# Half the products in the norm sums, and another order of parts in a fused attention and feed-forward kernel

## The chip, the cores and the metric

The kernel runs on one core of a Trainium2 chip. The metric is the device time of one execution in microseconds. TensorE (PE) multiplies, VectorE (DVE), ScalarE (ACT) and GpSimd (POOL) do the elementwise work, and SyncE (SP) issues the transfers. Each engine works through its own instructions in order and waits on counting semaphores.

## The reference

The input is x, 2048 tokens of 128 features. After a layer norm xn, the result is x + attention(xn) + stack(xn).

- The first attention is linear, with 8 heads of 16, rotary tables, a depthwise convolution of five taps over V, and a gate.
- The stack has six layers. Each is an attention over windows of 32 tokens (16 heads of 64), and then a gated feed-forward part.

```python
def attn_layer(x, Wqkv, qs, ksc, Wo):           # x is shifted by a token in half of its features
    q, k, v = ...                               # x @ Wqkv, 16 heads of 64
    q = l2norm(q) * qs
    k = l2norm(k) * ksc
    q = q * cos * scale + rotate_half(q) * sin * scale
    k = k * cos / scale + rotate_half(k) * sin / scale
    return local_attention(q, k, v) @ Wo        # softmax over this window of 32 and the one before
def ffn_layer(x, g, bln, W1, b1, W2, b2):
    a, gate = split((layernorm(x) * g + bln) @ W1 + b1)
    return a * gelu(gate) @ W2 + b2
for i in range(6):
    x = attn_layer(shift_tokens(x), ...) + x
    x = ffn_layer(shift_tokens(x), ...) + x
```

`l2norm` divides each head by the root of the sum of its 64 squares. Those sums are what the change touches.

## The kernel before

Everything is in float32. The tokens are cut into eight blocks of 256. With six layers that makes N = 48 steps, numbered m. A step has three parts that run one step apart: `a` makes values, keys and queries of block m, `b` is the window attention of block m-1, and `c` is the feed-forward part of block m-2. `LAG` holds these offsets.

Each part is cut into small functions, such as `a_x2` or `b_pt0`. The text `SCHEDULE` lists them in an order, and `run()` walks through it once per step on every engine. Each engine runs only the functions that it has, so the order of one name against another matters only within an engine. A name with `+1` runs one step earlier. Names in `EARLY` are done once by hand ahead of the loop.

The names that matter here, in the order in which data passes:

- `a_v0/1` (PE): the values, two calls of two PSUM banks each (`ps` banks 0 and 1). `a_vs` (ACT) copies them out as `Vs`.
- `a_x0` to `a_x3` and `a_y0` to `a_y3` (PE): the first and second half of the heads' features. Index 0 and 1 are keys, 2 and 3 queries. x goes to bank 0, y to bank 1.
- `a_mx`, `a_my` (DVE): two products each with the rotary tables, into `UV`. `a_sqx`, `a_sqy` (ACT): the squares, into `sq[:, index % 2, half]`. x and y are the two halves of a head. `a_rot` (POOL): two additions of 128x512 that finish the rotation.
- `a_norm0/1` (PE): sums the squares over each head by products with the 0/1 matrix `ind`. Side 0 is the keys', side 1 the queries'. It needs `sq_done`.
- `a_rck`, `a_lnk`, `a_rh`, `a_rl`, `a_sp`, `a_kn`: clamp (DVE), Ln and Exp (ACT), splitting and spreading of the keys' inverse norms, and their product with the keys (DVE). `b_rcq` (DVE), `b_lnq` (ACT: Ln, Exp), `b_rqt` (PE: transposes of `R`) and `b_rq` (DVE) do it for the queries.
- `b_s0` to `b_s3` (PE): scores (`ps<-KK,Qtb`), 0 and 1 for the first 128 tokens of the block. Then `b_scale`, `b_max` (DVE), `b_sub` (POOL), `b_exp` (ACT), `b_sum` (DVE), `b_nrm` (POOL), `b_pt` (PE transposes, `ps<-ident,E`), `b_pto` (ACT), `b_att` (PE, `ps<-PT,V`), `b_oto` (ACT, `OT`), `b_wo` and `c_wo` (PE, `ps<-OT,wo`).
- `c_xs`, `c_mu`, `c_zsq`, `c_var`, `c_rs`, `c_zn`, `c_zh`, `c_zl`: the layer norm. `c_h0` to `c_h2` (PE), `c_gelu0` to `c_gelu2` (ACT) and `c_hm0` to `c_hm2` (DVE) are the hidden features in three pieces, `c_down` (PE) and `c_fin` (DVE, line 907, writes `XA`) end the step.
- `w_h` (ACT) and `w_l` (POOL) split the next layer's weights, once in eight steps.

ScalarE's functions come from tables. `c_gelu2` is followed by a load written by hand (line 952) of the table that has both Ln and Exp. Where an activation needs a table that isn't there, the build puts a load ahead of it; in the kernel before, that happens once a step, ahead of `c_gelu0`.

The first attention works on all tokens ahead of the loop: 16 chunks of 128 tokens for q, k, v (`UV`, `qk1_done`), then four groups of 512 (`m_sums`, `m_conv`, `m_gate`, `m_out`), with the first functions of step 0 between them.

Of the kernel before, what the change touches and what calls it, by code (L numbers as in the profile page):

```python
# [54 lines left out]


SCHEDULE = """a_rot0 a_vs0 b_rcq a_v0 a_v1 a_x0 a_y0 b_rqt a_mx0 b_sub0 b_rq a_my0 b_s0 a_vs1 b_scale0 b_lnq b_s1 a_rot1
    b_nrm0 a_sqy0 a_x1 a_sqx0 b_max0 a_y1 a_mx1 a_xs+1 w_h0 b_sub1 w_h1 a_my1 c_xb a_sqy1 c_wo b_sum0 a_sqx1
    b_exp0 a_rck c_zl b_s2 b_scale1 c_xs a_norm0 a_xh+1 b_s3 b_max1 a_halo c_mu c_zn a_mx2 a_rl c_zsq a_lnk c_rs
    a_sqy2 w_l0 a_rh a_x2 c_var a_y2 a_my2 b_pto0 a_xl+1 b_pt0 b_pt1 b_pto1 c_zh b_sum1 b_nrm1 b_att0 a_sqx2  # L60
    a_kn0 b_att1 c_h0 a_sp0 b_exp1 b_oto0 a_sp1 c_gelu0 b_wo c_hm0 a_x3 a_rot2 c_h1 c_gelu1 b_pto2 a_kn1 b_pt2
    a_rot3 b_xb a_y3 c_hm1 c_wl b_pt3 a_mx3 c_h2 a_my3 a_sqy3 w_h2 c_hm2 w_l2 a_sqx3 b_pto3 b_att2 c_gelu2
    a_norm1 b_att3 w_l1 c_down c_fin c_wh b_oto1""".split()
# [71 lines left out]
def program(nc, a):  # L135

    with ExitStack() as ctx:
# [242 lines left out]
        def _(e):  # L380
# [265 lines left out]
            def m_conv(g):  # L646

                e.wait_ge(s["wc_done"], 1)
                if g:
# [1 line left out]
                for k, i in enumerate((2, 0, 1, 3, 4)):
                    lo, hi = max(0, 2 - i - g * T1), min(T1, S + 2 - i - g * T1)
                    x0 = 1 + g * T1 + i - 2
                    ins = mm(ps[:, 3, lo:hi], wc[:, i, :], XA[:, x0 + lo:x0 + hi], k == 0, k == KLEPE - 1,
                             skip_group_check=True)
# [618 lines left out]
```

## Time and profile before

| | us |
|---|---|
| median of three executions | 1723.54 |
| lowest, highest | 1702.29, 1724.12 |
| the profiled execution | 1709.0 |
| its span, first to last instruction | 1707.2 |
| PE busy | 1560.3 |
| DVE busy | 1239.2 |
| ACT busy | 1139.5 |
| POOL busy | 972.1 |

The profile shows one execution. The span is the time from the first to the last instruction, and the device time lies 1.8 us above it. Busy time is what an engine spent inside instructions; PE's weight loads are counted apart, as PEld. PE's clock has two levels, and "clock" is the mean share of the full one. Idle time before an instruction is put down to a releaser, the instruction that gave the last semaphore. "issue" stands for an idle time for which the profile shows no releaser.

### The profile page before, as it was taken

The numbers are of one execution on the slowest core, as the hardware profiler recorded it, in microseconds if no ns is written. First come the engines' busy times: TensorE is split into PE (matmuls) and PEld (weight loads), VectorE is DVE, ScalarE is ACT, GpSimd is POOL, SyncE is SP. The second block draws the span as 40 slices with busy tenths as digits, with TensorE's granted clock in tenths as the row PEclk, the third lists the DMA queues.
The fourth block names the chain that finished last, engine by engine and source line by source line (L and its number), as shares of the span: only waits on it lengthen the run. The fifth ranks groups of instructions, "written<-read, shape, count | busy, mean of one in ns | idle before, by whom it ended". The sixth has DMA issues, their size and how long they took to land. (4 is left out here: it accounts for less than half of the span.)

```text
span 1707.2 us, 75993 instructions
## 1 busy us (share of the span) xinstructions
PE 1560.3 (91%) x33938; PEld 1315.7 (77%) x33938; DVE 1239.2 (73%) x1958; ACT 1139.5 (67%) x2115; POOL 972.1 (57%) x709
## 2 busy tenths in 40 slices
PE   5879899999999989999998899999999999999987
PEld 4558788778788778877787787777777888788875
DVE  7676787777688677767767676787677678678772
ACT  2247576767667767676776677676767677767654
POOL 2155566656566656556665565575565576556551
PEclk9999999999999999999999999999999999999997
DMA  4265554555554556455456535545563555554440
GB/s 133 59 176 173 144 142 149 161 158 155 168 166 122 164 164 177 133 175 143 121 169 197 147 113 165 162 124 187 166 160 115 163 157 143 161 161 134 153 139 26
DMA packets 92422, 252.95 MB, mean 148 GB/s; under 512 B 23872, under 2 KB 30144, under 8 KB 91328
## 3 DMA queue, kind: packets, MB, share of 16 engines
q1 hardware_dynamic: 92096, 248.10, 49.3%
q8 instruction: 266, 4.36, 1.2%
q14 instruction: 60, 0.49, 0.1%
HBM read 44.59 MB, written 2.10 MB: 27 GB/s over the span
## 5 line engine op out<-in xcount | busy, mean ns | idle before, releaser
L789 DVE SCALAR_TENSOR_TENSOR UV<-ps,veca,rope 128x512 f32<-128x512 f32 x768 | 530.7, 743 | 169.6 <-PE ps L382 165.3
L1207 POOL TENSOR_TENSOR KK<-UV 128x512 f32<-128x512 f32 x192 | 241.9, 1281 | 373.2 <-DVE UV L789 370.3
L948 ACT ACTIVATE sq<-ps 128x512 f32<-128x512 f32 (+1 forms) x400 | 231.2, 580 | 246.6 <-PE ps L382 135.5
L1207 POOL TENSOR_TENSOR Qtb<-UV 128x512 f32<-128x512 f32 x192 | 242.4, 1283 | 87.4 <-DVE UV L789 87.4
L382 PE MATMUL ps<-xh,wh 128*128 128x256 f32 x768 | 254.8, 332 | 10.3 <-issue 8.0
L382 PEld LDWEIGHTS ps<-PT,V 64*64 64x64 f32 x12288 | 195.6, 136 | 65.5 <-ACT PT L948 34.9
L1212 POOL TENSOR_TENSOR E<-E,mx 128x1024 f32<-128x1024 f32 x96 | 182.7, 1903 | 95.9 <-DVE mx L862 95.9
L382 PE MATMUL ps<-PT,V 64*64 64x32 f32 x12288 | 211.8, 221 | 26.2 <-ACT PT L948 23.4
L1221 POOL TENSOR_TENSOR E<-E,ri 128x1024 f32<-128x1024 f32 x96 | 182.7, 1903 | 80.0 <-DVE ri L868 75.5
L382 PE MATMUL ps<-xl,wh 128*128 128x256 f32 x768 | 218.9, 285 | 5.1 <-issue 5.1
L382 PE MATMUL ps<-xh,wl 128*128 128x256 f32 x768 | 219.0, 285 | 2.6 <-issue 2.6
L382 PE MATMUL ps<-OT,wo 128*128 128x128 f32 x1536 | 200.4, 286 | 11.2 <-issue 4.0
L382 PEld LDWEIGHTS ps<-OT,wo 128*128 128x128 f32 x1536 | 188.0, 199 | 21.2 <-ACT OT L948 14.2
L382 PEld LDWEIGHTS ps<-KK,Qtb 64*32 64x32 f32 x12288 | 149.6, 105 | 56.4 <-issue 50.4
L382 PE MATMUL ps<-KK,Qtb 64*32 64x64 f32 x12288 | 163.1, 225 | 27.4 <-issue 27.2
L382 PEld LDWEIGHTS ps<-xh,wh 128*128 128x128 f32 x768 | 147.5, 192 | 43.3 <-ACT Vs L948 18.0
L948 ACT ACTIVATE Vs<-ps 128x512 f32<-128x512 f32 x192 | 114.8, 598 | 87.3 <-PE ps L382 81.0
L382 PEld LDWEIGHTS ps<-xh,wl 128*128 128x128 f32 x768 | 148.2, 193 | 6.9 <-issue 4.6
L382 PEld LDWEIGHTS ps<-xl,wh 128*128 128x128 f32 x768 | 147.9, 193 | 2.2 <-issue 2.2
L866 DVE TENSOR_REDUCE rs<-E 128x16 f32<-128x1024 f32 x96 | 117.0, 1219 | 28.6 <-ACT E L948 28.4
L856 DVE TENSOR_TENSOR E<-ps,rq 128x1024 f32<-128x1024 f32 x96 | 116.7, 1215 | 27.4 <-PE ps L382 27.2
L948 ACT ACTIVATE hid<-ps,vecc 128x256 f32<-128x256 f32 x144 | 68.0, 472 | 91.2 <-PE ps L382 90.6
(123 smaller groups left out, 3042.5 us busy)
## 6 DMA issues: line engine op xcount, KB each, us to landing
V<-Vs SPq DMA_DIRECT2D x672, 128.0 KB
KK<-KK SPq DMA_DIRECT2D x192, 256.0 KB
Qtb<-Qtb SPq DMA_DIRECT2D x192, 256.0 KB, 2.4
rope<-in_c_rope SPq DMA_DIRECT2D x48, 512.0 KB
raw<-in_Wqkv SPq DMA_DIRECT2D x6, 1536.0 KB, 7.3
V<-Vs SPq DMA_DIRECT2D x96, 64.0 KB
...
```

Source lines behind the costliest of these rows:

```text
L382: return e.matmul(out, lhsT, rhs, start=start, stop=stop, **kw)
L789: e.scalar_tensor_tensor(UV[:, p % 2, slot, :].rearrange("p (i t) -> p i t", i=2), ps[:, half, :].rearrange("p (i t) -> p i t", i=2), veca ...
L856: e.tensor_tensor(E[:, c].rearrange("p j r k -> p r j k"), ps[:, 2:4, :].rearrange("p r (j k) -> p r j k", k=KEYS), by_row.unsqueeze(3).br ...
L866: e.tensor_reduce(rs[:, c], heads(E[:, c]), AX.X, ALU.add).then_inc(s["rs_done"], 1)
L948: return e.activation(out, in_, f, **kw)
L1207: e.tensor_tensor(dst, u, v, op).then_inc(s["rot_done"], 1)
L1212: e.tensor_tensor(ev, ev, mx[:, c].unsqueeze(2).broadcast_to([P, H, KEYS]), ALU.subtract).then_inc(s["sub_done"], 1)
L1221: e.tensor_tensor(ev, ev, ri[:, c].unsqueeze(2).broadcast_to([P, H, KEYS]), ALU.mult).then_inc(s["pn_done"], 1)
```

## The change

- **Norm sums.** A new function `a_sum` on POOL adds the squares of both halves, in place, 128x512 per index, four a step. `a_norm` then has one product for each of four row groups where it had two, and waits for `sum_done`.
- **Order.** `SCHEDULE` is written anew. It now begins at another point of the step: the functions of block m+1 up to `a_x2` and block m's scores stand behind those of block m's queries.
- **First attention.** The 16 additions that finish the rotated q and k go from DVE to POOL. POOL's `low_parts` of the weights come after them. On PE, `m_sums(0)`, `m_conv(0)` and `m_gate(0)` stand ahead of `a_v(0, 0)`. The gates of the first two groups are made in halves of 256 columns.

```diff
-SCHEDULE = """a_rot0 a_vs0 b_rcq a_v0 a_v1 a_x0 a_y0 b_rqt a_mx0 b_sub0 b_rq a_my0 b_s0 a_vs1 b_scale0 b_lnq b_s1 a_rot1
...
+SCHEDULE = """a_y2 a_xs+1 c_xs a_xh+1 b_exp0 c_var b_pt0 b_pt1 a_sp0 b_max1 b_att0 w_h1 a_lnk c_zsq a_rh a_sqy2 c_zn a_my2
...
             def a_norm(m, side):
 
-                e.wait_ge(s["sq_done"], m * 8 + 4 * side + 4)
-                if side:
-                    e.wait_ge(s["rc_done"], m * 2 + 1)
-                elif m:
-                    e.wait_ge(s["rq_done"], m)
-                for half in range(2):
-                    for q in range(HQ):
-                        ins = mm(ps[q * W:(q + 1) * W, NORM, side * T:(side + 1) * T], ind[:, 0:W],
-                                 sq[:, q // 2, half, q % 2 * T:(q % 2 + 1) * T], half == 0, half == 1,
-                                 tile_position=(0, q * W))
+                e.wait_ge(s["sum_done"], m * 4 + 2 * side + 2)
+                for q in range(HQ):
+                    ins = mm(ps[q * W:(q + 1) * W, NORM, side * T:(side + 1) * T], ind[:, 0:W],
+                             sq[:, q // 2, 0, q % 2 * T:(q % 2 + 1) * T], tile_position=(0, q * W))
                 ins.then_inc(s["norm_done"], 1)
...
-            a_v(0, 0)
             m_sums(0)
             m_conv(0)
+            m_gate(0)
+            a_v(0, 0)
+            m_sums(1)
             a_v(0, 1)
-            m_gate(0)
-            m_sums(1)
             a_x(0, 0)
...
-                e.wait_ge(s["u1_done"], 3 * c + 3)
-                if c >= 2:
-                    e.wait_ge(s["kv_done"], c - 1)
-                e.tensor_tensor(UV[:, c % 2, 1, 0:2 * P], UV[:, c % 2, 0, 0:2 * P], UV[:, c % 2, 0, 2 * P:4 * P],
-                                ALU.add).then_inc(s["qk1_done"], 1)
...
+            for c in range(NCH):
+                q_and_k_turned(c)
+            e.wait_ge(s["b1_in"], 16 * 9)
+            e.tensor_tensor(wc, lrow, wb[:, 2 * P:3 * P].unsqueeze(1).broadcast_to([P, KLEPE, D]), ALU.mult).then_inc(s["wc_done"], 1)
             for i in range(3):
                 e.wait_ge(s[HIGH[i]], 1)
                 low_parts(i)
...
+            def a_sum(m, p):
+
+                e.wait_ge(s["sq_done"], m * 8 + 2 * p + 2)
+                e.tensor_tensor(sq[:, p % 2, 0, :], sq[:, p % 2, 0, :], sq[:, p % 2, 1, :],
+                                ALU.add).then_inc(s["sum_done"], 1)
+
```

The wait of `a_sqy` is unchanged: for index 0 and 1 it waits until the norm products of the step before have read `sq`.

What this does to one step on ScalarE, from `c_gelu0` to the keys' Ln and Exp, first before. `hid<-ps,vecc` are the three Gelus, `R<-R` and `R<-R,ln` are Ln and Exp, `Vs` is the copy of the values.

```order
L948 ACT_TABLE_LOAD
L948 ACTIVATE hid<-ps,vecc 128x256 x2
L948 ACTIVATE PT<-ps 128x512
L948 ACTIVATE sq<-ps 128x512 x2
L948 ACTIVATE PT<-ps 128x512
L948 ACTIVATE hid<-ps,vecc 85x256
L952 ACT_TABLE_LOAD
L948 ACTIVATE OT<-ps 128x512 x2
L948 ACTIVATE Vs<-ps 128x512 x4
L948 ACTIVATE R<-R 128x256
L948 ACTIVATE R<-R,ln 128x256
L948 ACTIVATE sq<-ps 128x512 x2
```

And after, on ScalarE, from the second Gelu (`hid`) of a step on. The line numbers are those of the changed file, where 948 is the load by hand.

```order
L944 ACTIVATE hid<-ps,vecc 128x256
L944 ACTIVATE OT<-ps 128x512 x2
L944 ACTIVATE sq<-ps 128x512 x2
L944 ACT_TABLE_LOAD
L944 ACTIVATE R<-R 128x256
L944 ACT_TABLE_LOAD
L944 ACTIVATE R<-R,ln 128x256
L944 ACT_TABLE_LOAD
L944 ACTIVATE hid<-ps,vecc 85x256
L948 ACT_TABLE_LOAD
```

The Ln and Exp of the queries moved from behind the hand-placed load to a place between the second and the third Gelu, and three loads came in. ACT's whole program has 97 loads before and 235 after.

On VectorE, before, around `b_rq` (`rq<-ps`, line 845) and the first `b_scale` (line 856). `UV` is `a_mx` and `a_my`, `R<-ps` is `b_rcq`.

```order
L816 TENSOR_SCALAR R<-ps 128x256
L789 SCALAR_TENSOR_TENSOR UV<-ps,veca,rope 128x512 x2
L845 TENSOR_SCALAR rq<-ps 128x32
L789 SCALAR_TENSOR_TENSOR UV<-ps,veca,rope 128x512 x2
L856 TENSOR_TENSOR E<-ps,rq 128x2x8x64
L862 TENSOR_REDUCE mx<-E 128x16
```

After, the same place on VectorE. `hid` is `c_hm2`, which follows the third Gelu.

```order
L812 TENSOR_SCALAR R<-ps 128x256
L785 SCALAR_TENSOR_TENSOR UV<-ps,veca,rope 128x512 x2
L895 SCALAR_TENSOR_TENSOR hid<-ps,vecc,hid 85x256
L841 TENSOR_SCALAR rq<-ps 128x32
L785 SCALAR_TENSOR_TENSOR UV<-ps,veca,rope 128x512 x2
L852 TENSOR_TENSOR E<-ps,rq 128x2x8x64
L858 TENSOR_REDUCE mx<-E 128x16
```

The third Gelu's product now stands ahead of `rq`, and with it ahead of the first scale of the scores.

On TensorE, before, around `b_rqt` (line 502, transposes of `R`). Ahead of it stands `a_y0`, behind it the masks and all scores of the first 128 tokens, `b_s0` and `b_s1` (`KK,Qtb`), then `a_x1`.

```order
L382 MATMUL ps<-xl,wh 128x256
L502 MATMUL ps<-ident,R 128x128 x2
L382 MATMUL ps<-mask,identb 32x512 x8
L382 MATMUL ps<-KK,Qtb 32x64 x64
L382 MATMUL ps<-xh,wh 128x256
```

After, on TensorE, from the end of `a_y0`. `sq,ind` are the query side's norm products (`a_norm1`), `zh,w1h 85x256` begins `c_h2`.

```order
L386 MATMUL ps<-xl,wh 128x256
L386 MATMUL ps<-sq,ind 32x256 x4
L386 MATMUL ps<-mask,identb 32x512 x8
L386 MATMUL ps<-KK,Qtb 32x64 x32
L386 MATMUL ps<-zh,w1h 85x256
```

The scores are in two pieces now. Behind `c_h2` come `a_x1`, `b_rqt`, `a_y1` and `b_s1`. Before, the query side's norm products stood between `b_att2` and `b_att3` of the step before, so that `c_down`, both `a_v`, `a_x0` and `a_y0` stood between them and `b_rqt`; now it is `b_s0`, `c_h2` and `a_x1`.

## Rows read from the trace of the kernel before

**Rows 1.** Page, part 1: busy us of each engine, its share of the span, instructions.
```profile
PE 1560.3 (91%) x33938; PEld 1315.7 (77%) x33938; DVE 1239.2 (73%) x1958; ACT 1139.5 (67%) x2115; POOL 972.1 (57%) x709
```

**Rows 2.** Timeline, line 907: start us, us, what, [idle before <-releaser].
```profile
202.75 0.48 DVE L907 SCALAR_TENSOR_TENSOR XA<-ps,vecc,XB 128x256 f32<-128x256 f32 x1 [3.08 <-PE ps L382]
...
1555.97 0.48 DVE L907 SCALAR_TENSOR_TENSOR XA<-ps,vecc,XB 128x256 f32<-128x256 f32 x1 [2.62 <-PE ps L382]
...
1587.55 0.48 DVE L907 SCALAR_TENSOR_TENSOR XA<-ps,vecc,XB 128x256 f32<-128x256 f32 x1 [2.62 <-PE ps L382]
...
1652.07 0.48 DVE L907 SCALAR_TENSOR_TENSOR XA<-ps,vecc,XB 128x256 f32<-128x256 f32 x1 [2.62 <-PE ps L382]
```

**Rows 3.** Waits of TensorE, 200 to 1600 us: us in total, times, longest us.
```profile
PE ps L382 <- issue: 44.4, 31, 3.7
...
PEld ps L382 <- ACT Vs L948: 37.1, 81, 0.5
PEld ps L382 <- ACT PT L948: 31.1, 42, 1.0
```

**Rows 4.** Cores: span and mean granted clock.
```profile
core 0: 1707.2 us, clock 0.980
```

**Rows 5.** Windows: us, PE, PEld, DVE, ACT, POOL busy, clock, DMA share, GB/s.
```profile
370.00:380.00 10.00, 6.86 (x100) 6.23 (x100) 6.56 (x9) 3.20 (x7) 6.70 (x5) 0.66 0.31 114
```

**Rows 6.** Timeline, TensorE: after the 3.14 us wait, and parts of one block.
```profile
374.32 0.58 PE L382 MATMUL ps<-xh,wh 128*128 128x256 f32 x1 [3.14 <-issue]
...
764.08 0.39 PE L382 MATMUL ps<-xh,wh 128*128 128x256 f32 x1
765.62 0.44 PE L502 MATMUL ps<-ident,R 128*128 128x128 f32 x2
...
771.52 1.95 PE L382 MATMUL ps<-OT,wo 128*128 128x128 f32 x16
```

**Rows 7.** Groups by form: busy us, mean ns | idle us before, releasers.
```profile
L1207 POOL TENSOR_TENSOR Qtb<-UV 128x512 f32<-128x512 f32 x192 | 242.4, 1283 | 87.4 <-DVE UV L789 87.4
...
L948 ACT ACTIVATE sq<-ps 128x512 f32<-128x512 f32 x384 | 226.9, 593 | 232.0 <-PE ps L382 120.9 <-DVE UV L789 105.7
...
L382 PE MATMUL ps<-sq,ind 128*32 128x256 f32 x1536 | 102.9, 385 | 8.8 <-ACT sq L948 7.4
...
L382 PE MATMUL ps<-wh,xh 128*128 128x512 f32 x192 | 90.1, 469 | 6.3 <-POOL xl L1181 3.6
...
L952 ACT ACT_TABLE_LOAD x49 | 62.9, 1283 | 1.6 <-PEq L1266 0.7
...
L948 ACT ACTIVATE R<-R,ln 128x256 f32<-128x256 f32 x96 | 48.9, 509 | 3.1
...
L1154 POOL TENSOR_TENSOR wl<-raw,wh 128x1024 fp32r<-128x1024 f32 x18 | 42.8, 2397 | 19.7 <-ACT wh L948 19.7
...
L752 DVE TENSOR_TENSOR UV<-UV 128x256 f32<-128x256 f32 x16 | 8.3, 519 | 0.6
```

**Rows 8.** Timeline, all engines, 799 to 812 us: from the scores to the first transpose.
```profile
799.97 1.53 PE L382 MATMUL ps<-KK,Qtb 64*32 64x64 f32 x128
...
801.69 1.21 DVE L856 TENSOR_TENSOR E<-ps,rq 128x1024 f32<-128x1024 f32 x1
...
804.08 2.72 DVE L789 SCALAR_TENSOR_TENSOR UV<-ps,veca,rope 128x512 f32<-128x512 f32 x4
...
807.26 1.22 DVE L866 TENSOR_REDUCE rs<-E 128x16 f32<-128x1024 f32 x1 [0.27 <-ACT E L948]
...
808.85 1.91 POOL L1221 TENSOR_TENSOR E<-E,ri 128x1024 f32<-128x1024 f32 x1
...
811.10 1.04 PE L556 MATMUL ps<-ident,E 128*128 128x128 f32 x8
```

**Rows 9.** Timeline, ScalarE: a table load and the Gelu behind it.
```profile
816.55 1.28 ACT L948 ACT_TABLE_LOAD   x1
817.84 0.47 ACT L948 ACTIVATE hid<-ps,vecc 128x256 f32<-128x256 f32 x1
```

More of the change, by code:

```diff
@@ L54 @@
 PTB, WO, NORM, FF = 4, 5, 6, 7
-SCHEDULE = """a_rot0 a_vs0 b_rcq a_v0 a_v1 a_x0 a_y0 b_rqt a_mx0 b_sub0 b_rq a_my0 b_s0 a_vs1 b_scale0 b_lnq b_s1 a_rot1
[L58 to L63, printed above, removed]
+HALVED_CONVS, HALVED_GATES = 0, 2
@@ new lines @@
+SCHEDULE = """a_y2 a_xs+1 c_xs a_xh+1 b_exp0 c_var b_pt0 b_pt1 a_sp0 b_max1 b_att0 w_h1 a_lnk c_zsq a_rh a_sqy2 c_zn a_my2
+    a_sp1 c_rs b_att1 a_kn0 a_rot1 a_sqx2 b_nrm0 b_pto0 c_h0 b_pto1 a_kn1 c_zh b_exp1 a_x3 a_y3 b_sum1 b_wo c_h1
+    a_mx3 a_v0+1 b_pt2 a_v1+1 c_hm0 b_pt3 a_xl+1 b_oto0 b_att2 c_gelu0 w_h2 b_att3 b_sub1 a_my3 c_zl a_x0+1 b_xb
+    c_hm1 a_sqy3 a_y0+1 a_sqx3 a_rot2 a_mx0+1 b_nrm1 a_norm1 a_vs0+1 b_pto2 w_l2 b_rcq+1 a_my0+1 b_s0+1 c_hm2
+    b_rq+1 b_pto3 a_mx1+1 a_vs1+1 c_gelu1 b_scale0+1 a_rot3 w_l1 c_h2 a_sum2 b_max0+1 a_x1+1 w_h0+1 b_rqt+1
+    c_xb+1 a_y1+1 a_sum3 b_s1+1 b_oto1 a_my1+1 a_sqy0+1 w_l0+1 a_sqx0+1 b_lnq+1 a_mx2+1 a_rck+1 a_sum0+1 c_fin
+    b_sum0+1 c_wo+1 a_rot0+1 b_scale1+1 c_wl a_sum1+1 a_x2+1 b_s2+1 c_gelu2 a_norm0+1 b_sub0+1 c_wh c_down
+    a_sqy1+1 b_s3+1 a_halo+1 a_rl+1 c_mu+1 a_sqx1+1""".split()
@@ L64 @@
 LAG = {"w": 0, "a": 0, "b": 1, "c": 2}
 EARLY = """a_xs0 a_xh0 a_xl0 a_halo0 a_v0 a_vs0 a_v1 a_vs1 a_x0 a_y0 a_mx0 a_my0 a_sqy0 a_sqx0 a_rot0
-    a_x1 a_y1 a_mx1 a_my1 a_sqy1 a_sqx1 a_rot1 a_norm0 a_sum0 a_rck0 a_lnk0 a_rh0 a_rl0 a_sp0 a_sp1 a_kn0 a_kn1
-    a_x2 a_y2 a_mx2 a_my2 a_sqy2 a_sqx2 a_rot2""".split()
+    a_x1 a_y1 a_mx1 a_my1 a_sqy1 a_sqx1 a_rot1 a_norm0 a_rck0 a_lnk0 a_rh0 a_rl0 a_sp0 a_sp1 a_kn0 a_kn1
+    a_x2 a_y2 a_mx2 a_my2 a_sqy2 a_sqx2 a_rot2 a_sum0 a_sum1 a_sum2""".split()
@@ L70, in part @@
 def part(token):
-    name, plus = (token[:-2], 1) if token.endswith("+1") else (token, 0)
+    plus = 1 if token.endswith("+1") else -1 if token.endswith("-1") else 0
+    name = token[:-2] if plus else token
     return name.rstrip("0123456789"), int(name[-1]) if name[-1].isdigit() else 0, LAG[token[0]] - plus
@@ L650, in m_conv @@
                     e.wait_ge(s["t2_done"], g)
[L651 to L655, printed above, removed]
+                for t0, t1 in pieces(g < HALVED_CONVS):
+                    for k, i in enumerate((2, 0, 1, 3, 4)):
+                        lo, hi = max(t0, 2 - i - g * T1), min(t1, S + 2 - i - g * T1)
+                        x0 = 1 + g * T1 + i - 2
+                        ins = mm(ps[:, 3, lo:hi], wc[:, i, :], XA[:, x0 + lo:x0 + hi], k == 0, k == KLEPE - 1,
+                                 skip_group_check=True)
                 ins.then_inc(s["cp_done"], 1)
@@ L661, in m_gate @@
                     e.wait_ge(s["o1_done"], g)
-                mm(ps[:, 4, :], wb[:, 3 * P:4 * P], XA[:, tokens_of(g)]).then_inc(s["gt_done"], 1)
+                for t0, t1 in pieces(g < HALVED_GATES):
+                    ins = mm(ps[:, 4, t0:t1], wb[:, 3 * P:4 * P], XA[:, 1 + g * T1 + t0:1 + g * T1 + t1])
+                ins.then_inc(s["gt_done"], 1)
             def m_out(g):
@@ L1128, in _ @@
             a_xh(0, 0)
+            m_den(0)
             a_vs(0, 0)
-            m_den(0)
+            m_den(1)
             a_vs(0, 1)
-            m_den(1)
             a_sqy(0, 0)
```

19 lines of the change are left out of this document (13 added, 6 removed).

## Prediction

> **What bounds the kernel now.** I read the page's first part first. TensorE (PE) is busy for 91% of the span, and no other engine passes 73% [rows 1]. The end of every block of 256 tokens is the write of XA (line 907). Of 48 such writes the second is at 202.75 and the 46th at 1652.07 us, so 44 blocks take 1449.3 us, 32.94 each. The shortest take 31.58 (1555.97 to 1587.55) [rows 2]. The 44 blocks thus hold 1449.3 - 44 x 31.58 = 60 us above the shortest pace. The waits of PE name most of it: 44.4 us in 31 waits with no releaser in the profile ("issue") [rows 3]. Such a wait can drag the clock: after one of 3.14 us at 374.32 the mean granted clock of ten microseconds was 0.66, so part of them ran at 1.2 GHz in place of 2.4; over the whole span it is 0.980, 34 us lost, at 31 waits about 1.1 each [rows 3 to 6]. So only some waits bring a fall. Inside even the shortest block PE's weight loads wait twice for the copy of values (ACT Vs, 37.1/81 = 0.46 us each) and once for the transposed probabilities (ACT PT, 31.1/42 = 0.74) [rows 3]. PE is the bound, but narrowly. The row to see is the first transpose: it starts at 811.10, 0.34 us after POOL's normalization ended (808.85 + 1.91 = 810.76), though PE had 9.6 us of other work since the scores ended at 801.50 [rows 8].
>
> **Norm products.** 1,536 products of 102.9 us fall to 768 [rows 7]. That is 1.07 us for each of the 96 calls, two a block, and half of each goes: 1.07 us a block less. The new additions on POOL are not in the trace. Below is nothing, if all are covered; above is the nearest row, POOL's 128x512 operation of 1.283 us [rows 7], times four. I take 1.28 each on POOL, 246 us in all, which leaves POOL at some 65%. Where they lie decides: the last ends before the key-side norm products are due, and that of a_sqx1 some 0.45 us before b_sub0 can begin (below). Without that cover each costs 1.28 us a block.
>
> **The order, on PE.** a_v0 and a_v1 now stand apart, with transposes between, and b_pt1, a_sp0 stand ahead of b_att0. The two Vs waits and the PT wait go: 2 x 0.46 + 0.74 = 1.7 us. So PE's own work in a block is 31.6 - 1.1 - 1.7 = 28.8; I take 29.1, since the small pauses at a change of bank stay.
>
> **The order, on ACT.** Here is what I rest on. Before, Ln and Exp of the query norms (b_lnq) ran under the table that a hand-placed load had set, and the three Gelus stood together: two loads a block. Now b_lnq stands between c_gelu1 and c_gelu2. The built program has five loads: Gelu, Ln, Exp, Gelu, and the one by hand; 235 in all where 97 were, 3 x 46 more. Each took 1.283 us [rows 7], and the activation behind it begins 0.01 later (816.55 + 1.28 = 817.83, then 817.84) [rows 9]. Below, a load costs nothing if ACT had the time; above, all of it lies on the path. That is 3.85 us of ACT a block, 177 in all. By the Trainium skill (ScalarE: Activation LUTs, What ACT_TABLE_LOAD costs) a drain of about 1.38 us comes on top of a load's 1.283. By that rule three more loads would add another 4.1 us a block, 182 over 44; the rows show no such pause, so the sum has none.
>
> **One block walked through.** Zero is the end of b_att3. Durations are those of [rows 6 to 9], or of the same operations in the same blocks (an OT copy 0.55, b_max0 1.22, c_hm 0.48, a transpose 0.45).
> - PE: a_x0, a_y0 (0.75 each), a_norm1 0.5, b_s0 1.2, c_h2 0.8, a_x1 0.75: at 4.8 it reaches b_rqt.
> - ACT: b_oto1 to 1.1; a_sqy0 must wait for a_norm1, 2.05 to 2.65; a_sqx0 to 3.2; load 4.5, Ln 4.9, load 6.2, Exp 6.7, load 8.0, Gelu 8.5, load 9.8.
> - b_rqt waits for Exp: **1.95 us**. Then y1 and b_s1 end at 8.7.
> - DVE's rq now stands behind c_hm2, which needs that Gelu: c_hm2 ends at 9.0, rq 9.2, a_mx1 10.6, b_scale0 11.85, b_max0 13.1. Before, b_scale0 began 0.2 us behind the scores (801.50, 801.69) [rows 8]; now 1.9.
> - PE: c_wo to 10.6. a_x2 needs a_sqx1, which follows load, a_sqy1 and halo on ACT, 11.35: **0.75**. b_s2, a_norm0 (its addition ends at 12.65), c_down, b_s3 end at 15.9.
> - DVE: c_xb, a_my1, a_mx2, a_rck, c_fin end at 17.0. c_mu needs c_fin's release of its bank: **1.15**. b_sum0 and the reciprocal (1.5) end at 18.5, b_nrm0 (1.91) at 20.5. PE's y2 and c_var were done at 18.5, so b_pt0 waits **2.1**.
> - DVE: b_scale1, a_rl, b_max1, c_zn, a_my2 end at 23.45; a_sp1 behind b_att0 waits **0.6**. Later 0.1 for c_hm0. Then c_h0, a_x3, a_y3, b_wo, c_h1, values, transposes and b_att2, b_att3 end at 35.7.
>
> Waits 6.65 + work 29.1 = **35.75 us a block**, against 31.58. Without new loads the same walk has b_scale0 right behind b_s1: 9.3 us of chain against 7.8 of work up to b_pt0, 1.5 of wait, and 0.6 at a_sp1, 31.2 in all. So the loads cost about 4.5 a block, through two engines that queue behind them.
>
> **Layer ends.** POOL's w_l1 and w_l0 (2.4 us each [rows 7]) now stand around the additions that a_norm1 and a_norm0 need: up to 3 us, five times, 15.
>
> **The start.** The 16 additions of 0.519 move from DVE to POOL, the weights' low parts go behind them, and the first attention's sums, convolution and gate now precede the first a_v, which waited 3.6 us for POOL's xl. At least nothing, at most 8.3 + 3.6 = 12 [rows 7]; I take 10, as a wait there can cost clock too. Halved gates are two products for one, 0.
>
> **Sum.** 44 x 35.75 = 1573. The "issue" waits can fall into PE's new pauses; I keep half of 60, 30. Layers 15. Outside the 44 blocks the span had 257.9; minus 10, plus 8 for the extra loads of the blocks there, 256. That is 1874 of span, 1876 with the 1.8 around it (profiled execution 1709.0 over span 1707.2). The median of three is 1723.54, above the profiled one; I put **1880**.
>
> **Rivals.**
> - *The loads are hidden (faster).* If b_lnq came early enough, a block is 31.2: 44 x 31.2 + 30 + 15 + 248 = 1666, 2.5% under 1709. It decides if Exp ends before 4.8 in the walk, for which a_sqx0 would have to end by 1.4. That is against the wait for a_norm1 at 2.0. Full cover of every wait would be 1573. Chance 0.05 together.
> - *Loads and savings cancel (within 2%).* A block of 31.6 to 32.7, if DVE and ACT catch up in their slack (ACT at 67% [rows 1]): with the 301 of the sum beside the 44 blocks, 1690 to 1740. 0.07.
> - *The clock falls too.* Pauses of 1.95, 1.15 and 2.1 come close together. A fall cost (1 - 0.66) x 10 = 3.4 us [rows 5]; in every block that is 150, so 2030, in half of them 1955. For it: the pauses recur. Against: the 31 waits lost only 1.1 each on average, and the work behind the transposes waits for DVE anyway. 0.12.
> - *A load holds ACT longer than its row.* If the new ones held it for their 1.28 once more, 3 x 1.28 x 44 = 169, 2050. Against it stands the 0.01 behind the load [rows 9]. 0.01.
> - *POOL binds.* With 246 us more, an addition ahead of b_sub0 late by its full 1.28 gives +56, 1936. 0.04.
> - Forecast: 0.71.
>
> The low end, 1790, is a block of 33.8, where half of the walk's extra waits overlap; the high end, 1960, is the clock's fall in half of the blocks. About 2% is what a measurement of this kernel can tell from no change. Faster 0.05, within 2% 0.07, slower 0.88.
>
> **What would show it.** Right: 235 loads of 1.28 us; PE waiting for R (b_rqt) in nearly every block by about 2 us; "POOL E" ahead of the transposes at about 2 us, where it is under 0.4; no waits for Vs; norm products at half; 35 to 36 us between writes of XA. Wrong: loads that overlap other work, DVE's rq not behind the Gelu, or PE's idle time unchanged.

## The result, and the profile after

The changed kernel takes 1823.84 us (median of four, 1817.48 to 1827.95), the kernel before 1718.82 (1702.29 to 1724.12). The ratio is 1.0625, with a 95% interval of 1.054 to 1.071. The prediction was 1880, with a range of 1790 to 1960: the direction came out, and so did the wait for Exp on which it rests; the size was 56 us too large, and several terms behind it were off, some of them in opposite directions. The profiled execution took 1827.95, its span 1826.1. Against the sum's 1874 of span that is 48 less.

Busy time on the page, part 1, answers to [rows 1]:

```profile
PE 1548.6 (85%) x33174; PEld 1311.2 (72%) x33174; DVE 1244.2 (68%) x1942; ACT 1324.4 (73%) x2253; POOL 1226.4 (67%) x917
```

PE works 12 us less and its share falls from 91 to 85%. ACT works 185 us more. The groups by form say with what, and answer to [rows 7] (`L1217` is `a_sum`; the load by hand, `L948`, has a row of its own):

```profile
L1217 POOL TENSOR_TENSOR sq<-sq 128x512 f32<-128x512 f32 x192 | 244.8, 1286 | 351.6 <-ACT sq L944 351.1
...
L944 ACT ACT_TABLE_LOAD x186 | 238.6, 1283 | 3.4
L948 ACT ACT_TABLE_LOAD x49 | 62.9, 1283 | 1.6 <-PEq L1280 0.7
L386 PE MATMUL ps<-sq,ind 128*32 128x256 f32 x768 | 61.4, 391 | 6.1 <-POOL sq L1217 6.1
```

There are 235 loads of 1.283 us, as read from the built program. An addition costs POOL 1.286 us, where the prediction took 1.283 from its neighbour. The norm products are half in number, but their busy time falls from 102.9 to 61.4 us, not to 51.5.

The writes of XA (now line 903, timeline) answer to [rows 2]:

```profile
225.04 0.48 DVE L903 SCALAR_TENSOR_TENSOR XA<-ps,vecc,XB 128x256 f32<-128x256 f32 x1
260.27 0.47 DVE L903 SCALAR_TENSOR_TENSOR XA<-ps,vecc,XB 128x256 f32<-128x256 f32 x1
...
1751.79 0.48 DVE L903 SCALAR_TENSOR_TENSOR XA<-ps,vecc,XB 128x256 f32<-128x256 f32 x1
1780.05 0.49 DVE L903 SCALAR_TENSOR_TENSOR XA<-ps,vecc,XB 128x256 f32<-128x256 f32 x1 [1.65 <-PE ps L386]
```

The second and the 46th write are 1555.0 us apart, 35.34 a block where it was 32.94. Single blocks take 35.20 to 35.9 (35.23 from 225.04 to 260.27), those at a layer's end 36.9, and the last of the 44, with fewer parts running beside it, 28.26. Below, the typical block is the length at which most blocks of a kernel lie, 35.23 here.

The waits of PE (200 to 1600 us: us in total, times, longest) answer to [rows 3]:

```profile
PE ps L500 <- ACT R L944: 85.4, 39, 2.5
PE ps L554 <- POOL E L1232: 53.7, 39, 1.6
PE ps L386 <- DVE UV L785: 24.9, 39, 0.6
PE ps L386 <- ACT sq L944: 13.3, 24, 1.2
PE ps L386 <- DVE XA L903: 6.2, 13, 0.7
...
PE ps L386 <- issue: 1.9, 5, 1.0
```

Four of the predicted waits stand there in each of the 39 blocks or in many of them: `b_rqt` for the Exp, 85.4/39 = 2.19 us; `b_pt0` for POOL's normalization, 1.38; `a_sp1` for `UV`, 0.64; `a_x2` for `a_sqx1` (`sq`), 0.55 where it occurs. The last row is the one that was not expected: the 44.4 us of "issue" waits are down to 1.9.

One block on the timeline answers to [rows 8, 9]. On ScalarE (`sq` is `a_sqy0` and `a_sqx0`, `hid` the third Gelu), VectorE, POOL and PE:

```profile
1028.74 1.09 ACT L944 ACTIVATE sq<-ps 128x512 f32<-128x512 f32 x2 [1.17 <-PE ps L386]
...
1029.84 1.28 ACT L944 ACT_TABLE_LOAD   x1
...
1031.13 0.42 ACT L944 ACTIVATE R<-R 128x256 f32<-128x256 f32 x1
...
1031.57 1.28 ACT L944 ACT_TABLE_LOAD   x1
...
1032.86 0.51 ACT L944 ACTIVATE R<-R,ln 128x256 f32<-128x256 f32 x1
1033.39 1.28 ACT L944 ACT_TABLE_LOAD   x1
1033.43 0.44 PE L500 MATMUL ps<-ident,R 128*128 128x128 f32 x2 [2.25 <-ACT R L944]
...
1034.68 0.47 ACT L944 ACTIVATE hid<-ps,vecc 85x256 f32<-85x256 f32 x1
...
1035.17 1.28 ACT L948 ACT_TABLE_LOAD   x1
1035.19 0.48 DVE L895 SCALAR_TENSOR_TENSOR hid<-ps,vecc,hid 85x256 f32<-85x256 f32 x1 [4.41 <-ACT hid L944]
...
1035.59 0.18 DVE L841 TENSOR_SCALAR rq<-ps 128x32 f32<-128x32 f32 x1
...
1037.00 1.21 DVE L852 TENSOR_TENSOR E<-ps,rq 128x1024 f32<-128x1024 f32 x1
...
1042.55 0.48 DVE L903 SCALAR_TENSOR_TENSOR XA<-ps,vecc,XB 128x256 f32<-128x256 f32 x1
...
1042.94 1.21 DVE L862 TENSOR_REDUCE rs<-E 128x16 f32<-128x1024 f32 x1
...
1044.52 1.90 POOL L1232 TENSOR_TENSOR E<-E,ri 128x1024 f32<-128x1024 f32 x1 [0.59 <-DVE ri L864]
```

The zero of the walk, the end of `b_att3`, is about 1026.45 here. The Exp ends at 1033.37 = 6.9 (6.7 in the walk), `b_rqt` starts at 7.0 (6.75), `c_hm2`, the third Gelu's product, at 8.7 (8.5), `b_scale0` at 10.55 (10.6), `b_nrm0` at 18.1 (18.5). VectorE sits idle 4.41 us in front of `c_hm2`, and `rq` stands behind it. This stretch went as walked.

### The profile page after: what moved, and what is told of

The parts are those of the page before. It is cut to its first block and busy times, and to the rows that moved or that the text cites. A ratio compares the mean times of both kernels' runs of the same rounds, so it can differ in the third digit from the quotient of the medians.

```text
span 1826.1 us, 74700 instructions
## 1 busy us (share of the span) xinstructions
PE 1548.6 (85%) x33174; PEld 1311.2 (72%) x33174; DVE 1244.2 (68%) x1942; ACT 1324.4 (73%) x2253; POOL 1226.4 (67%) x917
## 3 DMA queue, kind: packets, MB, share of 16 engines
q1 hardware_dynamic: 92096, 248.10, 46.1%
## 5 line engine op out<-in xcount | busy, mean ns | idle before, releaser
L1217 POOL TENSOR_TENSOR sq<-sq 128x512 f32<-128x512 f32 x192 | 244.8, 1286 | 351.6 <-ACT sq L944 351.1
L895 DVE SCALAR_TENSOR_TENSOR hid<-ps,vecc,hid 128x256 f32<-128x256 f32 x144 | 69.1, 480 | 457.1 <-ACT hid L944 457.1
L944 ACT ACTIVATE sq<-ps 128x512 f32<-128x512 f32 (+1 forms) x400 | 221.7, 579 | 100.4 <-PE ps L386 92.1
L386 PE MATMUL ps<-xh,wh 128*128 128x256 f32 x768 | 243.5, 317 | 17.2 <-ACT sq L944 15.8
L386 PE MATMUL ps<-OT,wo 128*128 128x128 f32 x1536 | 211.9, 296 | 0.3 <-ACT OT L944 0.3
L386 PEld LDWEIGHTS ps<-OT,wo 128*128 128x128 f32 x1536 | 199.4, 210 | 6.8 <-issue 4.1
L386 PEld LDWEIGHTS ps<-KK,Qtb 64*32 64x32 f32 x12288 | 153.3, 110 | 39.6 <-issue 26.2
L386 PE MATMUL ps<-KK,Qtb 64*32 64x64 f32 x12288 | 174.6, 233 | 8.0 <-issue 5.2
L944 ACT ACTIVATE Vs<-ps 128x512 f32<-128x512 f32 x192 | 109.5, 598 | 91.2 <-PE ps L386 85.7
L944 ACT ACTIVATE PT<-ps 128x512 f32<-128x512 f32 x192 | 109.5, 596 | 89.3 <-PE ps L554 89.1
L554 PE MATMUL ps<-ident,E 128*128 128x128 f32 x768 | 111.6, 279 | 65.6 <-POOL E L1232 65.6
```

Of the source, the lines that this page charges most:

```text
L386: return e.matmul(out, lhsT, rhs, start=start, stop=stop, **kw)
L554: ins = e.transpose(ps[:, (PTB, WO)[i % 2], h * P:(h + 1) * P], E[:, c, i % 2 * HQ + h, :, :], ident[:, :])
L895: e.scalar_tensor_tensor(hid[0:width, i, :], ps[0:width, FF, T:2 * T], vecc[0:width, j // G % 2, B1A + i:B1A + i + 1], hid[0:width, i, :], ...
L944: return e.activation(out, in_, f, **kw)
L1217: e.tensor_tensor(sq[:, p % 2, 0, :], sq[:, p % 2, 0, :], sq[:, p % 2, 1, :], ALU.add).then_inc(s["sum_done"], 1)
```

## The experiments

Names are those of the runs. Each was timed beside the kernel before, whose medians there lay between 1709.66 and 1717.62 us, so ratios are compared, not times. Where a length of block "at the full clock" is given, it is that of the blocks, from one write of XA to the next, in which the mean granted clock was 1.00. None of the twelve leaves out a part of the result. A diff shows the part of `SCHEDULE` or of the code that differs.

**How much is the loads, and is it their number or their place?** The first run puts a load of the table that has both Ln and Exp at the head of `b_lnq`, so that one load stands ahead of Exp in place of two.

```diff
+                logarithm_and_exponential()
```

> The changed kernel, with a load of the table that has both Ln and Exp ahead of the queries' Ln: four loads a block instead of five. My theory (the loads between the second and third Gelu hold the transposes of R on TensorE and, through the third Gelu, rq on VectorE) has Exp 1.28 us earlier, the wait for R down from 2.2 us to 0.9, and the first scale of the scores 1.28 earlier: 46 x 1.28 = 59 us less than the changed kernel's 1824, about 1765. Rival one (the new order and the additions on GpSimd are long by themselves, the loads lie in slack): 1810 or more. Rival two (ScalarE's busy time counts wherever it stands): also 1765.

Measured: 1763.18, ratio 1.0322 (1.0272 to 1.0373). The typical block is 33.94, the wait of `b_rqt` 37.2/41 = 0.91. One load less, with nothing else moved, takes 1.3 us out of a block, its whole length.

The Trainium skill (ScalarE: Activation LUTs, Table sets: the hidden batching unit) counts one load for ln and then exp. The trace of the changed kernel has two, at 1029.84 and 1031.57, one ahead of each; here it takes the load by hand to get to one.

The second run moves the queries' Ln and Exp behind the third Gelu, which leaves two loads a block:

```diff
-    a_sqx0+1 b_lnq+1 a_mx2+1
+    a_sqx0+1 a_mx2+1
...
-    b_s2+1 c_gelu2 a_norm0+1
+    b_s2+1 c_gelu2 b_lnq+1 a_norm0+1
```

> The changed kernel, with the queries' Ln and Exp moved behind the third Gelu and the load by hand: two loads a block. My theory: the third Gelu must wait for c_h2, which ends at 3.95 us in the walk, so Gelu 4.4, load 5.7, Ln 6.1, Exp 6.65: TensorE's wait for R stays near 1.9 us of its 2.2. But rq is no longer behind a late Gelu, the first scale starts right behind the scores, and the waits for GpSimd's E (1.4) and ScalarE's sq (0.3) nearly go: 33.3 us a block instead of 35.2, about 1740. Rival one (order): 1800 or more. Rival two (busy time): 3 x 1.28 x 46 = 177 less, 1647.

Measured: 1776.35, ratio 1.0403 (1.0359 to 1.0446), a miss by 36 us. This kernel has 97 loads in all and is slower than the one above with 191. Its `b_rqt` waits 87.0/41 = 2.1 us, since two loads (the Gelu's and the one by hand) still stand between the squares and the Exp. So that wait goes by how many loads stand in front of the Exp, not by how many there are.

The time is another matter. Two neighbouring blocks of this kernel (us, PE, PEld, DVE, ACT, POOL busy, clock, DMA share, GB/s):

```profile
1013.00:1046.73 33.73, 29.58 (x699) 25.46 (x706) 25.04 (x39) 23.29 (x44) 24.10 (x19) 1.00 0.48 141
1046.73:1081.79 35.06, 30.90 (x699) 26.65 (x705) 24.98 (x37) 23.59 (x44) 24.41 (x19) 0.95 0.50 143
```

At the full clock a block takes 33.73, which is 0.2 less than the 33.94 of the kernel above. But in 18 of the 44 blocks PE's clock falls after the wait for `R`, and those take 35.0 (36.8 at a layer's end), some 1.25 more. With the wait of 0.91 no block of the kernel above has a fall. So what makes this kernel the slower one is the falls that came with its longer wait: 18 x 1.25 = 22 us, less the 9 that 44 full-clock blocks win, is the 13 between the two.

The next run takes them all away from there: `c_h2` and the third Gelu come ahead of the squares.

```diff
-    a_x0+1 b_xb
+    a_x0+1 c_h2 b_xb
...
-    a_mx0+1 b_nrm1
+    a_mx0+1 c_hm2 b_nrm1
...
-    b_oto1 a_my1+1 a_sqy0+1 w_l0+1 a_sqx0+1 b_lnq+1 a_mx2+1
+    b_oto1 c_gelu2 a_sqy0+1 a_sqx0+1 b_lnq+1 a_my1+1 w_l0+1 a_mx2+1
```

> The changed kernel, with c_h2 moved up behind a_x0 on TensorE, the third Gelu right behind b_oto1 on ScalarE, then the squares, then Ln and Exp, and c_hm2 behind a_mx0: two loads a block, and nothing waits for a late Gelu. My theory: Gelu ends at 2.05, the load at 3.3, squares 4.4, Exp 5.35, so the wait for R falls to about 0.4, and the softmax chain starts behind the scores: 31.7 us a block, about 1670. Rival one (order alone is long): 1800 or more. Rival two (busy time): 1647, as the kernel with Gelu first.

Measured: 1688.15, ratio 0.9882 (0.9841 to 0.9924), a miss by 18. It is the fastest kernel of the study, 1.2% under the kernel before. The typical block is 32.26 us. Its waits of PE, in the same stretch:

```profile
PE ps L554 <- POOL E L1232: 58.5, 42, 1.7
PE ps L386 <- ACT sq L944: 30.4, 49, 0.8
PE ps L386 <- DVE UV L785: 26.5, 42, 0.6
```

The wait for `R` is gone. So the three extra loads, with what queues behind them, cost 35.23 - 32.26 = 3.0 us a block and 7.4% in all, more than the whole loss. The run also moves `c_h2` and `c_hm2`, and the three loads without those moves were not tried, so the 3.0 belongs to the loads and to the places of the third Gelu and its neighbours together. But the wait of `b_pt0` is 58.5/42 = 1.39 us, what it was with five loads (1.38). It was never the loads'.

**Is it VectorE's queue?** By the theory `rq` suffers since it stands behind `c_hm2`. This run moves `c_hm2` behind `b_scale0` and keeps the five loads.

```diff
-    b_s0+1 c_hm2 b_rq+1
+    b_s0+1 b_rq+1
...
-    b_scale0+1 a_rot3
+    b_scale0+1 c_hm2 a_rot3
```

> The changed kernel with all five loads, but on VectorE rq and the first scale stand ahead of c_hm2. My theory: rq then follows the transposes of R at 7.2 us in the walk and not the third Gelu at 9.0, the first scale starts 1.7 us earlier, and TensorE's wait for GpSimd's E (1.4 us in 39 of 39 blocks) goes: about 60 us less, 1765; the wait for R stays at 2.2. If VectorE's queue is not how the loads reach the scores, nothing moves: 1824.

Measured: 1810.16, ratio 1.0603 (1.056 to 1.0646), a miss by 45. On VectorE:

```profile
1097.20 1.22 DVE L852 TENSOR_TENSOR E<-ps,rq 128x1024 f32<-128x1024 f32 x1
...
1103.69 0.48 DVE L903 SCALAR_TENSOR_TENSOR XA<-ps,vecc,XB 128x256 f32<-128x256 f32 x1 [0.60 <-PE ps L386]
1104.10 1.21 DVE L862 TENSOR_REDUCE rs<-E 128x16 f32<-128x1024 f32 x1
```

`b_scale0` now starts 0.1 us behind the scores (their end is 1097.08), but the sum of the same rows still starts behind `c_fin`, and `c_fin` waits for PE's `c_down`. Of the 1.5 us that `b_scale0` won, most ends there, and `b_pt0` waits 51.5/38 = 1.36 us. What comes through is seen at the full clock: a block takes 34.66, 0.56 less than the 35.22 of the changed kernel. In 25 of the 44 blocks the clock falls, and those take 35.3. So VectorE's queue is worth 0.56 us a block, under half of what the theory gave it (60 us over 44 blocks), and with the falls 0.2 of it is left on average (35.34 and 35.12).

**Is the wait of `b_pt0` set by `c_fin` ahead of `b_sum0`?** On top of the order with the early Gelu:

```diff
-SCHEDULE = """a_y2 a_xs+1
+SCHEDULE = """a_y2 c_mu a_xs+1
...
-    a_sum0+1 c_fin b_sum0+1
+    a_sum0+1 b_sum0+1 c_fin
...
-    a_rl+1 c_mu+1 a_sqx1+1
+    a_rl+1 a_sqx1+1
```

> The kernel with the early Gelu, but on VectorE b_sum0 ahead of c_fin, and on TensorE c_mu behind a_y2. TensorE's wait for GpSimd's E ahead of the transposes stays 1.38 us in every block in all four kernels so far, with five, four and two loads. My theory: it is set by the new order itself. b_sum0 stands behind c_fin, which waits for c_down; from the end of c_down to the transposes lie c_fin, b_sum0, the reciprocal and b_nrm0, 4.0 us, and TensorE has 2.6 of other work. Then b_sum0 starts 0.5 us earlier here and the wait falls to about 0.9, 1665 against 1688. If the wait comes from the softmax chain as a whole (scale, max, sub, exp), 1688.

Measured: 1701.39, ratio 0.9900 (0.9852 to 0.9947), a miss by 36. The intervals of this and of 0.9882 overlap. PE's waits:

```profile
PE ps L386 <- ACT sq L944: 59.1, 89, 0.8
PE ps L386 <- ACT hid L944: 20.4, 43, 0.5
PE ps L386 <- DVE UV L785: 10.8, 27, 0.4
PE ps L386 <- DVE XA L903: 9.3, 22, 1.1
```

No row `POOL E` is left, which shows that `c_fin` ahead of `b_sum0` set that wait (`c_mu` moved too, but PE has the same work between `c_down` and `b_pt0` either way). But most of its 58.5 us came back: the waits for squares grew by 28.7, 20.4 for `hid` and 9.3 for XA are new, and those for `UV` shrank by 15.7. And the clock falls in 7 of the 44 blocks, where it fell in one. PE had idled for one chain and now idles for the next.

**What are the additions worth?** Three runs. The new order with all products and no additions:

```diff
-                e.wait_ge(s["sum_done"], m * 4 + 2 * side + 2)
-                for q in range(HQ):
...
+                for half in range(2):
+                    for q in range(HQ):
...
-            def a_sum(m, p):
```

> The changed kernel in its new order, but without the additions on GpSimd: each norm call has its eight products again. My theory: the additions are covered and each of the two calls a block gets 0.54 us longer on TensorE; the query side's call stands ahead of a_sqy0, so Exp and all behind it also come that much later. So 1.07 us a block more, 48 blocks: about 1875. If the additions cost on their way what they bring (GpSimd goes back from 1226 to 982 us busy), it is 1824 or less.

Measured: 1844.96, ratio 1.0739 (1.0686 to 1.0792), a miss by 30. At the full clock a block takes 35.67, 0.44 above the change's 35.23; in 25 of the 44 the clock falls, and those take 36.07, so that on average a block is 0.6 longer. The two waits on ACT's `R` and POOL's `E` are unchanged (87.5/39 and 52.5/39).

The same edit in the order with the early Gelu:

> The order of the run with the Gelu early (two table loads in a block, ratio 0.988 to before, blocks of 32.26 us), but with all products of the norm and without POOL's additions; the same result is computed. Theory: with the loads out of the way PE's own work sets the block, so the 0.45 to 1.07 us of products that the additions save come back: 33.0 us a block at 0.75, ratio 1.005 to 1.02, 1712 to 1740 us. Rival: the wait at PT for the scaled weights (1.38 us) is set by another chain, PE's extra products lie in it or in the stretch behind the additions, and nothing changes: 0.985 to 0.995, 1680 to 1700 us.

Measured: 1714.07, ratio 1.0009 (0.9989 to 1.003), blocks of 32.70: the time is in what was expected, the ratio just under it. Against 0.9882 with the additions that is 1.3%, 22 us. So 0.44 us of the 1.07 come through at the full clock in both orders, and up to 0.6 with the falls. Where the rest goes is in the rows of these two runs. Without the additions PE waits 12.8 us in 48 waits for `sq`, with them 30.4 in 49, which is 0.30 and 0.70 us a block. And the norm products are busy for 104.1 and 61.4 us, over 48 blocks 0.89 a block less; 0.89 - 0.40 = 0.49, near the 0.44 of the block. Products saved ahead of a wait make the wait longer.

And the additions in the old order (with `a_norm1` behind `a_v0` of the next step, `a_norm0` behind `b_s3`, `a_rot1`, `b_nrm0` and `b_sub1` later on POOL, and the new start):

```diff
-SCHEDULE = """a_rot0 a_vs0 b_rcq a_v0 a_v1 a_x0
+SCHEDULE = """a_rot0 a_sum0 a_vs0 b_rcq a_v0 a_norm1-1 a_v1 a_x0
...
-    a_sqx1 b_exp0
+    a_sqx1 a_sum1 b_nrm0 b_sub1 b_exp0
...
-    a_norm0 a_xh+1 b_s3 b_max1 a_halo c_mu
+    a_xh+1 b_s3 a_norm0 b_max1 a_halo a_rot1 c_mu
```

> The order of the kernel before, with the additions and the halved products, and the changed start; two loads a block. The additions stand where GpSimd has room, a_rot1 behind the first normalization, a_norm0 behind b_s3, a_norm1 of the step before between the two a_v. My theory: TensorE is the bound there, so the halved products bring 1.07 us a block and the Vs wait is filled: 48 x 1.07 = 51 and up to 10 for the start, about 1650 where the kernel before has 1710. If GpSimd becomes the bound (1220 of 1650, 74%) by a late a_rot1 or normalization, 1700 or more.

Measured: 1733.58, ratio 1.0084 (1.0055 to 1.0114), a miss by 84. PE's waits:

```profile
PE ps L385 <- issue: 45.0, 32, 3.5
PE ps L385 <- POOL sq L1216: 36.1, 27, 1.7
...
PE ps L553 <- POOL E L1231: 17.7, 35, 2.3
```

Here the additions stand in POOL's way: PE waits 36.1/27 = 1.3 us for one of them, and `POOL E` rises from 3.7 to 17.7. This run also keeps all of the "issue" waits (45.0). So they don't go with the norm products.

**What is the start worth?** The old order and all products, with the new first attention alone (its additions on POOL and the halved gates too):

```diff
+            m_gate(0)
+            a_v(0, 0)
...
+            for c in range(NCH):
+                q_and_k_turned(c)
```

> The order of the kernel before and its full norm products, with only the first attention and the start changed (additions of rotated q and k on GpSimd, weights' low parts behind them, sums, convolution and gate ahead of a_v, halved gates). My prediction had 10 us for it; TensorE's wait for POOL xl went from 3.62 to 1.07 + 1.83 us in the changed kernel and the clock stayed full from 46 to 100 us where it was 0.94. So 3 to 8 us less than the kernel before, 1703 to 1707; if the start does nothing, 1710.

Measured: 1707.09, ratio 0.9931 (0.9908 to 0.9954). That is 12 us, the upper bound of the prediction, but the trace doesn't show it at the start. The first write of XA:

```profile
165.99 0.48 DVE L908 SCALAR_TENSOR_TENSOR XA<-ps,vecc,XB 128x256 f32<-128x256 f32 x1 [2.62 <-PE ps L385]
```

In the kernel before it comes at 165.36, and the stretch outside the 44 blocks is 257.9 us there and 258.0 here. PE's wait for POOL's `xl` is down from 3.6 to 0.2, but its waits for the moved additions grew from 2.1 to 3.7 (an addition takes POOL 0.724 us where it took DVE 0.519), and 1.1 us of wait for `Qtb` came. The two profiled executions differ by 3.4 us, all of it inside the 44 blocks, where the "issue" waits are 40.5 in place of 44.4. What the ratio's 12 us come from is open.

**Do the "issue" waits hang on the long run of scores?** In the old order `b_s0` and `b_s1` stand together, 128 small products. On top of the run before:

```diff
-    a_v1 a_x0 a_y0 b_rqt
+    a_v1 a_x0 b_s0 a_y0 b_rqt
...
-    a_my0 b_s0 a_vs1
+    a_my0 a_vs1
```

> The kernel with the changed start alone (old order, full norm products, 1707 us), with one move: b_s0 stands ahead of a_y0 and b_rqt, so that the two halves of the first scores, 128 small products together, are no longer one run. The idle times of TensorE with no releaser (issue) are 28 to 32 in every kernel with the old order, 40 to 45 us, and 1 to 5 in every kernel with the new order, whether it has pauses elsewhere or not. My theory: they come with long runs of small products and not with a busy engine, so here they fall to a few and with them 40 us and some falls of the clock: about 1660. The rival (a full TensorE leaves the issue no slack, and the pauses of the new order hide it): 28 or so remain, 1707.

Measured: 1708.41, ratio 0.9981 (0.9959 to 1.0002), a miss by 48. PE's waits:

```profile
PE ps L385 <- ACT sq L949: 22.6, 62, 1.0
PE ps L385 <- issue: 19.7, 17, 2.6
```

The "issue" waits halve, from 40.5/28 to 19.7/17, by this move alone. But the shortest block grows from 31.59 to 32.60, with new waits for squares, and the time is 0.5% worse. The position of the scores takes part in those waits; what else does is open.

The same with the additions, `a_norm0` taken from ahead of `b_s3` to behind `c_mu`, and `a_norm1` behind the second `a_v`:

```diff
-    a_v0 a_v1 a_x0 b_s0
+    a_v0 a_v1 a_norm1-1 a_x0 b_s0
...
-    b_sub0 b_rq
+    b_sub0 a_sum0 b_rq
...
-    c_mu c_zn
+    c_mu a_norm0 c_zn
```

> As the kernel with split scores, with the additions on GpSimd and the halved norm products, placed by what the runs showed: a_sum0 behind b_sub0, a_rot1 behind the second b_sub, a_norm0 behind c_mu, a_norm1 of the step before behind a_v1, where TensorE waited for Vs. If the additions are covered now, each call saves 0.5 us: 30.8 us in the shortest block and about 1620 to 1640. If they delay GpSimd's normalization or a_norm0 as in the kernel with sums in the old order (waits for POOL sq of 0.9 us a block), 1665 or more.

Measured: 1784.96, ratio 1.0427 (1.0393 to 1.046), where 1620 to 1640 was expected. PE now waits for the input of `c_mu`, which had been covered:

```profile
PE ps L385 <- ACT zs L943: 56.3, 36, 1.8
...
PE ps L385 <- issue: 19.6, 12, 4.6
```

With 56.3/36 = 1.56 us at `c_mu`, and a fall of the clock in 32 of the 44 blocks (34.5 with one, 33.1 without), it tells nothing of the additions beside split scores. It is a failed experiment, since with `a_norm0` gone from ahead of it only `b_s2` and `b_s3` stand between `c_wo` and `c_mu`.

**Can the wait of `a_sp1` be taken off the best order?** The maximum goes behind `a_my2`; two parts not shown here move with it, `c_zl` ahead of `b_sub1` on POOL and `b_oto0` ahead of `b_exp1` on ScalarE.

```diff
-    a_sp0 b_max1 b_att0
+    a_sp0 b_att0
...
-    c_zn a_my2 a_sp1
+    c_zn a_my2 b_max1 a_sp1
```

> The order of the run with the Gelu early, with three parts moved: the second half's maximum behind my2 on VectorE, c_zl ahead of b_sub1 on POOL, b_oto0 ahead of b_exp1 on ScalarE. Theory: the wait of the a_sp1 products for UV (26.5 us over 42 places, 0.6 us each) goes and is not replaced: 44 x 0.6 = 26 us less at best, 1660 to 1670 us, ratio 0.970 to 0.978. Rival: the later maximum holds up the second half's softmax, so that c_h1 or the weights of the second half come about 0.5 us later and PE waits there: 0.985 to 0.995, 1680 to 1700 us; by more than 1 us, slower than the run with the Gelu early.

Measured: 1743.82, ratio 1.0179 (1.0154 to 1.0204); the rival won, by its dearer form. Waits of PE, then VectorE on the timeline:

```profile
PE ps L386 <- DVE hid L895: 59.1, 41, 1.5
```

```profile
999.10 1.20 DVE L858 TENSOR_REDUCE mx<-E 128x16 f32<-128x1024 f32 x1
...
1003.66 1.22 DVE L862 TENSOR_REDUCE rs<-E 128x16 f32<-128x1024 f32 x1 [1.10 <-ACT E L944]
...
1006.32 0.47 DVE L895 SCALAR_TENSOR_TENSOR hid<-ps,vecc,hid 128x256 f32<-128x256 f32 x1
```

The 0.6 us at `a_sp1` are gone. But the maximum stands behind `c_zn` and `a_my2` and is 1.7 us later (999.10, where `c_zn` begins at 997.39), `c_zl` holds POOL 0.3 us more ahead of `b_sub1`, so the Exp of the second half is late, VectorE stands 1.10 us in front of `b_sum1`, and `c_hm0` behind it comes late for `c_h1`: 59.1/41 = 1.44 us. The moved `b_oto0` is no part of it: it ends at 1002.37, before POOL's `b_sub1` at 1002.54, and the Exp starts at 1002.57. What waits for ACT on VectorE holds up what stands behind it, as `rq` does behind `c_hm2` in the changed kernel.

## Why the prediction was right, and where it was wrong

It was right in what it rests on: the loads in front of the Exp make PE wait at `b_rqt` in every block. It was wrong in most of what it put behind that wait, and its time is as near as it is because terms that were too high (the walk, the "issue" waits) stand beside terms that were too low (PE's own work, the stretch outside the blocks).

| term of the sum | predicted | measured |
|---|---|---|
| typical block | 35.75 | 35.20 to 35.35 |
| waits of PE in it | 6.65 | 4.8 (189 us over 39.6 blocks) |
| PE's own work | 29.1 | 30.5 |
| layer ends, five | 15 | 5 x 1.7 = 8.5 |
| "issue" waits kept | 30 | 1.9 |
| outside the 44 blocks | 256 | 271.1 |
| span | 1874 | 1826.1 |

**The loads.** Right in number, length and place. "So the loads cost about 4.5 a block, through two engines that queue behind them" was too high: they cost 3.0, and by the run with `rq` first VectorE's queue is 0.56 of it. The walk without loads left 1.5 us at `b_pt0` and took that order for 31.2; it took 32.26. The wait of `b_pt0` is `c_fin`'s, shown by the run with `b_sum0` first.

**The wait of `b_pt0`.** 2.1 predicted, 1.38 measured. The walk was 0.4 us late with `b_nrm0`, and PE came later than thought. The predicted 1.15 us for `c_mu` are 0.43 in the block shown, and 6.2/13 where they occur.

**PE's own work.** 1.4 us too low. The products saved brought 0.44 us in place of 1.07 at the full clock, which is 0.6 of it. The clock fell more often, in 23 of the 44 blocks: typical ones with a fall hold 4.4 us of waits and 30.9 of work, those without 5.0 and 30.3, so the mean holds 0.3 us for it. The remaining 0.5 no run names. Windows of one microsecond in another block, after its 2.25 us for `R` (columns as above), and the means of that block and of the one before it:

```profile
1103.00:1104.00 1.00, 0.05 (x1) 0.05 (x1) 0.00 (x0) 0.97 (x3) 1.00 (x1) 1.00 0.85 193
1104.00:1105.00 1.00, 1.00 (x7) 1.00 (x8) 0.00 (x0) 1.00 (x1) 0.15 (x1) 0.73 0.95 213
1105.00:1106.00 1.00, 1.00 (x45) 0.77 (x48) 0.29 (x1) 0.97 (x3) 0.00 (x0) 0.50 0.86 197
...
1042.55:1077.76 35.21, 29.86 (x706) 25.53 (x688) 24.75 (x39) 27.10 (x46) 24.17 (x19) 1.00 0.47 138
1077.76:1113.08 35.32, 30.54 (x662) 26.20 (x651) 24.70 (x39) 27.09 (x46) 24.19 (x19) 0.95 0.47 137
```

The clock is 0.50 (1.2 in place of 2.4 GHz) for some three microseconds. The wait ended at 1103.95, the fall begins in the window behind it.

**Rival "the clock falls too".** It happened, in half of the blocks as in its cheaper form, and cost next to nothing here: this block took 35.32, one without a fall 35.21, and the medians of the two kinds of block differ by 0.04. A fall was priced at 3.4 us from [rows 5]. What it costs by itself is 1.1 to 1.25 us, as the kernel with the Gelu first shows (33.73 and 35.0). Here the slow stretch ends in PE's waits for `a_sqx1` (0.56) and for `c_mu` (0.43), which vanish in return (no wait of PE is listed between 1103.95 and 1114). With `rq` first, `c_mu` has no such wait, and a fall costs 0.6; with the Gelu first neither wait is there, and it costs 1.25, though `b_pt0` still waits 1.4 us. That wait takes nothing up: its chain starts at `c_down`, which PE itself does behind the slow stretch. So the case against the rival, that the work behind waits anyway, held for this order and not for all.

**"I keep half of 60, 30"**: the step that missed most, 28 us. In the new order the "issue" waits are 0.3 to 9.2 us in the nine kernels that have it, with or without additions, with two, four or five loads. In the old order they are 40 to 45, and 20 with the scores split. So it is the order that makes them; of single moves only the split of the scores was tried, and it halves them.

**Blocks, the rest.** 44 x 0.47 = 21 us too many in the walk, 6.5 in the layer ends, and 7 in the last block, which was counted at full length.

**Outside the blocks.** The step that failed here is the start. The sum took 10 us off; the trace of the run with the start alone shows nothing of it outside the 44 blocks (258.0 us, before 257.9), and that its ratio gives 12 is luck for this term. So the stretch is 13 us longer than before, not 2 shorter. With the early Gelu it is 259.3 (1686.6 less 1427.3). So 11.8 of it are the loads, where the sum had 8, and 1.4 the rest of the change. In the new order the first write of XA comes later (189.77, before 165.36), but what follows the 46th is shorter (46.1, before 55.1).

**The rule on a drain** (the Trainium skill, ScalarE: Activation LUTs, What ACT_TABLE_LOAD costs): the 235 rows hold 1.283 us each, and the Ln at 1031.13 starts 0.01 us behind its load. No further pause shows. The 182 us that the prediction worked out by this rule, 2062 in all, did not come, and neither did the 2050 of the rival by which a load holds ACT longer than its row.

**Rivals "loads hidden", "cancel", "POOL binds".** The first needed Exp before 4.8 in the walk; it came at 6.9. The run with the early Gelu is what it would have looked like, and it is 32.26, not 31.2. POOL is busy 67%, and PE waits 3.9 us in 5 places for its additions.
